# Normalising moved to GpSimd, and the last tile's steps redistributed, in an attention and FFN kernel

### What is the reference?

```python
T, D = 2048, 1024                    # per core: x is [T, D]
q, k, v = x @ Wq + bq, x @ Wk + bk, x @ Wv + bv
logits = where(causal, -inf, q @ k.T)            # key after query is masked
read = (softmax(logits, axis=queries) / 32) @ v  # softmax over the query axis
x = layernorm(x + (x + read))
s = x @ Win + bin_                               # [T, 64]
g = einsum('tmh,mh->tm', relu(s[..., None] * W1 + b1), W2) + b2   # 16 hidden per m
z = layernorm(x + (g @ Wout + bout))
```

### Which lines change?

GpSimd does the second normalising of tiles 0 to 11 and of the second half of tile 15, each as one tensor_scalar; ScalarE's queue issues the store of that half. Tile 15's relus go four to ScalarE and four to VectorE, so a second column of the offset matmul (four one-column matmuls more) gives tile 15 its own bias, and the order of its FFN matmuls follows. Tile 14's sum over the FFN output runs in two halves, one ahead of tile 15's scaled copy `sev(15)` and one behind it. At the start the eighth cast of the first block is done in two halves of 256 columns, and the matmuls of tokens 256 and up wait for the second.

```diff
@@ -114,7 +114,7 @@
     b1x = sbl("b1x", [128, 8], F32)
     bin2 = sbl("bin2", [128, 1], F32)
     b2c = sbl("b2c", [M, 1], F32)
-    b2x = sbl("b2x", [M, 1], F32)
+    b2x = sbl("b2x", [M, 2], F32)
     nb1 = sbl("nb1", [128, 8], F32)
     b1h = sbl("b1h", [128, 8], BF16)
     bqkv = sbl("bqkv", [128, 24], BF16)
...
@@ -251,6 +252,8 @@
                     for i in range(4):
                         if kc == 0 and b == 0 and i == 3:
                             t.wait_ge(aBv, 1)
+                        if kc == 7 and b == 0 and vt == 0 and i == 2:
+                            t.wait_ge(vX0, 9)
                         if kc == 0 and b >= 1:
                             t.wait_ge(vV, 8 * (b - 1) + 4 * vt + i + 1)
                         ins = vmm(4 * b + i, vt, kc, i)
@@ -387,7 +390,10 @@
             v.tensor_copy(bvrh, bvrf).then_inc(vBr, 1)
             for kc in range(NDC):
                 v.wait_ge(sX0[kc], 16)
-                v.tensor_copy(xT3[:, kc, 0:512], x0f[:, kc * 512:(kc + 1) * 512]).then_inc(vX0, 1)
+                for c in range(0, 512, 256 if kc == 7 else 512):
+                    w = 256 if kc == 7 else 512
+                    v.tensor_copy(xT3[:, kc, c:c + w],
+                                  x0f[:, kc * 512 + c:kc * 512 + c + w]).then_inc(vX0, 1)
             v.wait_ge(aBv, 1)
 
             for n in range(32):
@@ -483,7 +489,7 @@
             for kc in range(NDC):
                 s.dma_start(out=x1f[:, kc * 512:(kc + 1) * 512],
                             in_=xt_h[1, kc, :, :]).then_inc(sX1[kc], 16)
-            s.wait_ge(vX0, 8)
+            s.wait_ge(vX0, 9)
             s.dma_start(out=winf, in_=win_h).then_inc(sWin, 16)
             s.dma_start(out=w1c[:, :], in_=w1c_h).then_inc(sFb, 16)
             s.dma_start(out=b1c[:, :], in_=b1c_h).then_inc(sFb, 16)
@@ -523,6 +529,16 @@
         def _(g):
             g.wait_ge(pU, 1)
             g.dma_start(out=w2d[:, :], in_=w2d_h).then_inc(sFfn, 16)
+            for it in range(12):
+                g.wait_ge(vNm2, it + 1)
+                g.wait_ge(aRs2, it + 1)
+                g.tensor_scalar(xsl(it), xsl(it), nmean[:, 16 + it:17 + it],
+                                rstd[:, 16 + it:17 + it], ALU.add, ALU.mult).then_inc(gZ, 1)
+            g.wait_ge(vBn, 7)
+            g.wait_ge(vMv, 3)
+            g.wait_ge(aRt, 3)
+            g.tensor_scalar(xsl(15)[:, 512:1024], xsl(15)[:, 512:1024], mv[:, 2, 0:1],
+                            rstd[:, 31:32], ALU.subtract, ALU.mult).then_inc(gZ, 1)
 
         @block.tensor
         def _(t):
@@ -633,11 +649,11 @@
                 ins.then_inc(pO, 1)
 
             def ffn_g_last(it):
-                for n, k in enumerate((0, 5, 1, 6, 2, 7, 3, 4)):
-                    if k < NRA:
+                for n, k in enumerate((0, 4, 1, 5, 2, 6, 3, 7)):
+                    if k < NRA - 1:
                         t.wait_ge(aH, NRA * it + k + 1)
                     else:
-                        t.wait_ge(vH, (8 - NRA) * it + k - NRA + 1)
+                        t.wait_ge(vH, (8 - NRA) * it + k - NRA + 2)
                     ins = t.matmul(g15_ps, w2d[:, k * 128:(k + 1) * 128],
                                    HT[:, (it % 2) * D + k * 128:(it % 2) * D + (k + 1) * 128],
                                    start=(n == 0), stop=(n == 7))
@@ -649,6 +665,9 @@
             for k in range(NRA, 8):
                 ins = t.matmul(ps[:, BANK7:BANK7 + 1], w2d[:, k * 128:(k + 1) * 128], b1h[:, k:k + 1],
                                start=(k == NRA), stop=(k == 7))
+            for k in range(NRA - 1, 8):
+                ins = t.matmul(ps[:, BANK7 + 1:BANK7 + 2], w2d[:, k * 128:(k + 1) * 128],
+                               b1h[:, k:k + 1], start=(k == NRA - 1), stop=(k == 7))
             ins.then_inc(pB2, 1)
             for s in range(LATE):
                 for c in range(NCH[s]):
@@ -780,13 +799,13 @@
                     v.wait_ge(pO, it - 1)
                 v.tensor_scalar(gTs[0:M, (it % 2) * 128:(it % 2) * 128 + 128],
                                 (g15_ps if it == 15 else g_ps)[0:M, :],
-                                b2x[:, 0:1], None, ALU.add).then_inc(vG, 1)
+                                b2x[:, it // 15:it // 15 + 1], None, ALU.add).then_inc(vG, 1)
 
             def vrelu(it):
                 v.wait_ge(pT, it + 1)
                 if it >= 2:
                     v.wait_ge(pG, it - 1)
-                for k in range(NRA, 8):
+                for k in range(NRA - it // 15, 8):
                     v.tensor_scalar(HT[:, (it % 2) * D + k * 128:(it % 2) * D + (k + 1) * 128],
                                     s2_ps, w1c[:, k:k + 1], nb1[:, k:k + 1],
                                     ALU.mult, ALU.max).then_inc(vH, 1)
@@ -805,6 +824,19 @@
                 v.wait_ge(vZp, it + 1)
                 v.tensor_scalar(nmean[:, 16 + it:17 + it], ysum[:, 16 + it:17 + it], -1.0 / D,
                                 None, ALU.mult).then_inc(vNm2, 1)
+
+            def zsum_half(it, h):
+                v.wait_ge(pO, it + 1)
+                v.scalar_tensor_tensor(half(xsl(it), h), half(xsl(it), h), rstd[:, it:it + 1],
+                                       half(pair(SLOT["o", it]), h), ALU.mult, ALU.add,
+                                       accum_out=ysum[:, 16 + it + h:17 + it + h]
+                                       ).then_inc(vZp, 1)
+
+            def zmean_halves(it):
+                v.wait_ge(vZp, it + 2)
+                v.tensor_scalar(nmean[:, 16 + it:17 + it], ysum[:, 16 + it:17 + it],
+                                ysum[:, 17 + it:18 + it], -1.0 / D,
+                                ALU.add, ALU.mult).then_inc(vNm2, 1)
 
             def half(a, h):
                 return a[:, h * 512:(h + 1) * 512]
@@ -844,13 +876,8 @@
                 v.tensor_scalar(half(xsl(it), h), half(xsl(it), h), mv[:, 2, 0:1],
                                 rstd[:, 16 + it:17 + it], ALU.subtract, ALU.mult).then_inc(vZ, 1)
 
-            def norm2(it):
-                v.wait_ge(aRs2, it + 1)
-                v.tensor_scalar(xsl(it), xsl(it), nmean[:, 16 + it:17 + it],
-                                rstd[:, 16 + it:17 + it], ALU.add, ALU.mult).then_inc(vZ, 1)
-
             v.wait_ge(pB2, 1)
-            v.tensor_tensor(b2x[:, :], b2c[:, :], ps[0:M, BANK7:BANK7 + 1],
+            v.tensor_scalar(b2x[:, :], ps[0:M, BANK7:BANK7 + 2], b2c[:, 0:1], None,
                             ALU.add).then_inc(vB1, 1)
             v.wait_ge(vB1, 4)
             for s in range(LATE):
@@ -867,8 +894,6 @@
                     smax(s, 1)
                 if s == LATE - 1:
                     gev(s - 3)
-                if s >= 4:
-                    norm2(s - 4)
                 if 3 <= s < LATE - 1:
                     gev(s - 3)
                 scale(s)
@@ -899,16 +923,16 @@
             resid_part(15, 1, 512, 384)
             resid_part(15, 2, 896, 128)
             moments(1, 3, 5)
+            zsum_half(14, 0)
             sev(15)
+            zsum_half(14, 1)
             vrelu(15)
-            zsum(14)
+            zmean_halves(14)
             gev(15)
-            zmean(14)
             zpre_half(15, 0)
             zpre_half(15, 1)
             moments(2, 2, 7)
             norm2_half(15, 0)
-            norm2_half(15, 1)
 
         @block.scalar
         def _(a):
@@ -971,7 +995,7 @@
                 a.wait_ge(pT, it + 1)
                 if it >= 2:
                     a.wait_ge(pG, it - 1)
-                for k in range(NRA):
+                for k in range(NRA - it // 15):
                     a.activation(HT[:, (it % 2) * D + k * 128:(it % 2) * D + (k + 1) * 128],
                                  st_ps, AF.Relu, bias=b1x[:, k:k + 1],
                                  scale=w1c[:, k:k + 1]).then_inc(aH, 1)
@@ -1007,6 +1031,9 @@
             stat2(14)
             norm2(14)
             root(2, 31)
+            a.wait_ge(gZ, 13)
+            a.dma_start(out=z_h[15 * 128:16 * 128, 512:1024],
+                        in_=xsl(15)[:, 512:1024]).then_inc(sZst, 16)
 
         @block.sync
         def _(s):
@@ -1016,15 +1043,14 @@
                             ).then_inc(sXs[it], 16)
             for it in range(NT):
                 if it == NT - 1:
-                    for h in range(2):
-                        s.wait_ge(vZ, it - 2 + h)
-                        s.dma_start(out=z_h[it * 128:(it + 1) * 128, h * 512:(h + 1) * 512],
-                                    in_=xsl(it)[:, h * 512:(h + 1) * 512]).then_inc(sZst, 16)
+                    s.wait_ge(vZ, 1)
+                    s.dma_start(out=z_h[it * 128:(it + 1) * 128, 0:512],
+                                in_=xsl(it)[:, 0:512]).then_inc(sZst, 16)
                     break
                 if it >= NT - 4:
                     s.wait_ge(aZ, it - 11)
                 else:
-                    s.wait_ge(vZ, it + 1)
+                    s.wait_ge(gZ, it + 1)
```

(3 more changed lines are left out.)

### What did one profiled run look like?

How to read it: one execution, slowest core, us unless ns; L and a number is a source line. 1 busy time by engine, 2 the same in 40 slices (tenths; PEclk the granted TensorE clock), 3 DMA queues, 4 the chain that set the end, 5 groups by cost and what they waited for, 6 DMA issues and landing times.

```text
span 319.5 us, 5932 instructions; the slowest of 8 cores (316.7 to 319.5 us)
## 1 busy us (share of the span) xinstructions
PE 297.6 (93%) x2069; PEld 150.6 (47%) x2069; DVE 156.5 (49%) x374; ACT 153.3 (48%) x331; POOL 18.7 (6%) x35
## 2 busy tenths in 40 slices
PE   3769999999999999999999999999999999999950
PEld 0224444444457456445554555554554555555530
DVE  1243333342010004355656966864664676768764
ACT  4347100000422230544767677576655776766753
POOL 0003990000000000000000000000000000000000
PEclk9999999999999999999999999999999999999975
DMA  6999999999700692000000321330231231111113
GB/s 161 318 318 286 155 157 166 163 162 163 120 2 2 170 294 98 0 0 2 1 2 0 132 93 47 128 128 36 103 131 69 68 131 69 67 68 66 69 66 132
DMA packets 16255, 34.68 MB, mean 109 GB/s; under 512 B 2465, under 2 KB 4513, under 8 KB 16226
## 3 DMA queue, kind: packets, MB, share of 16 engines
q1 hardware_dynamic: 10016, 25.44, 23.7%
q0 software_dynamic: 6208, 8.86, 19.1%
q10 hardware_dynamic: 2, 0.00, 0.0%
HBM read 34.76 MB, written 8.39 MB: 135 GB/s over the span
## 4 chain that ended last, share of the span: by engine, by line
PE 89%; DMA 3%; SPq 3%; DVE 1%; issue 1%; ACT 1%; DVEq 0%; ACTq 0%
PE ps L544 18%; PE ps L588 17%; PE ps L235 15%; PE ps L560 13%; PE ps L278 9%; PE ps L358 4%; DMA Kp_sb<-wv 3%; PE ps L628 2%; PE ps L618 2%; SPq L476 1%; PE ps L371 1%; SPq L478 1%; PE ps L601 1%; PE ps L572 1%; PE ps L576 1%
## 5 line engine op out<-in xcount | busy, mean ns | idle before, releaser
L235 PE MATMUL ps<-wv_sb,xT_sb 128*128 128x512 bf16 x256 | 59.3, 392 | 6.2 <-DVE xT_sb L390 3.9
L544 PE MATMUL ps<-xT_sb,Kp_sb 128*128 128x512 bf16 (+3 forms) x320 | 62.1, 347 | 0.0
L588 PE MATMUL ps<-V_sb,P_sb 128*128 128x512 bf16 x256 | 61.3, 379 | 0.0
L235 PEld LDWEIGHTS ps<-wv_sb,xT_sb 128*128 128x128 bf16 x256 | 24.9, 99 | 41.0 <-issue 13.9
L560 PE MATMUL ps<-xT_sb,B_sb 128*128 128x512 bf16 x192 | 43.4, 379 | 0.0
L544 PEld LDWEIGHTS ps<-xT_sb,Kp_sb 128*128 128x128 bf16 x320 | 29.2, 98 | 27.3 <-issue 0.7
L975 ACT ACTIVATE HT_sb<-ps,b1x_sb,w1c_sb 128x128 bf16<-128x128 f32 x80 | 29.7, 460 | 25.2 <-PE ps L612 25.2
L467 ACT ACTIVATE B_sb<-ps 128x1024 bf16<-128x1024 f32 x8 | 7.9, 1026 | 60.3 <-PE ps L278 60.3
L396 DVE TENSOR_TENSOR V_sb<-ps,bvb_sb 128x512 bf16<-128x512 f32 x32 | 19.9, 683 | 33.1 <-PE ps L235 33.1
L588 PEld LDWEIGHTS ps<-V_sb,P_sb 128*128 128x128 bf16 x256 | 23.9, 98 | 25.0
L920 ACT ACTIVATE P_sb<-ps,eb_sb 128x1024 bf16<-128x1024 f32 (+7 forms) x24 | 20.7, 863 | 22.4 <-DVE eb_sb L724 22.3
(11 more groups left out here) (112 smaller groups left out, 259.0 us busy)
## 6 DMA issues: line engine op xcount, KB each, us to landing
xs_sb<-x SPq DMA_DIRECT2D x16, 512.0 KB, 4.6
z<-xs_sb SPq DMA_DIRECT2D x15, 512.0 KB, 2.8
Kp_sb<-wv SPq DMA_DIRECT2D x16, 256.0 KB, 9.7
P_sb<-xt SPq DMA_DIRECT2D x16, 256.0 KB, 10.0
xT_sb<-xt POOLq DMA_DIRECT2D x8, 256.0 KB, 9.9
wkT_sb<-wkT POOLq DMA_DIRECT2D x8, 256.0 KB, 21.3
wqT_sb<-wqT POOLq DMA_DIRECT2D x8, 256.0 KB, 22.2
P_sb<-wvT POOLq DMA_DIRECT2D x1, 2048.0 KB, 41.9
```

The source lines that it names most:

```text
L235: return t.matmul(ps[:, k * 1024 + vt * 512:k * 1024 + vt * 512 + 512], xT[:, kc * T + tt * 128:kc * T + tt * 128 + 128], wv[:, kc * D + v ...
L544: ins = t.matmul(ps[:, BASE[k] + s0:BASE[k] + s0 + sw], Kp[:, kc * T + jc * 128:kc * T + jc * 128 + 128], xT[:, kc * T + i0 + s0:kc * T + ...
L588: ins = t.matmul(ps[:, k * 1024 + vt * 512:k * 1024 + vt * 512 + 512], P[:, o:o + 128], V[:, jc * VS + vt * 512:jc * VS + vt * 512 + 512], ...
```

### How long did it take before?

| | before |
|---|---|
| time, median of 3 runs | 320.12 us (320.06 to 320.56) |
| the profiled execution | 321.04 us |
| its span, slowest core | 319.5 us (cores 316.7 to 319.5) |
| PE busy | 297.6 us (93%) |
| DVE (VectorE) busy | 156.5 us (49%) |
| ACT (ScalarE) busy | 153.3 us (48%) |
| POOL (GpSimd) busy | 18.7 us (6%), 35 instructions |
| DVE normalising of tiles 0 to 11 (L849) | 12 of 813 ns, 9.8 us busy, 16.0 us idle ahead of them |

### What did the forecast say?

TensorE was taken to bound the middle, so only start and tail could move the end. Start zero, relus 0.2 us won, stores 0 to 0.3 won, end ±0.3: about minus 0.2 in 320.12, giving 319.9 us, 8 in 10 between 319.2 and 320.7.

### What happened to the run time?

Run time went up by 0.62%.

The changed kernel takes 322.09 us (321.48 to 322.72, 6 runs) where the kernel before takes 320.15 us beside it: a ratio of 1.0062, 95% interval 1.0047 to 1.0077. It is slower by 1.9 us. The profiled execution took 321.87 us, with a span of 320.3 us on the slowest core.

The account below looks back on a forecast made before the run.

Parts of the forecast that it names:

- The step that failed: End: GpSimd's second half of tile 15, started with VectorE's first, ends between 315.9 and 316.6 us: minus 0.3 to plus 0.3 us.
- The strongest rival in the prediction: End: GpSimd and VectorE hinder each other over SBUF, last halves run one after the other; 320.9 us, chance 0.17.
- The middle: Middle: TensorE is the limit and doesn't wait on the normalising, so lifting twelve 0.81 us normalisings off VectorE buys nothing.
- four one-column matmuls: Before the scores: four extra one-column matmuls cost about 0.2 us, cancelling the start's gain.
- four relus on each engine and tile 14's sum in halves: Tail: ScalarE ends 0.37 us sooner, but VectorE's four relus end near 309.15 rather than 309.31 us: 0.2 us won.
- VectorE's relus were to be pushed back: Tail: the second half of tile 14's sum pushes VectorE's relus from 307.48 to about 307.75 us.
- That tile 14 is stored sooner: Tail: tile 14, stored some 0.8 us sooner, may free the queues for the last stores: 0 to 0.3 us won.
- the halved cast: Start: half of the eighth cast (0.43 us) releases two value matmuls about 0.2 us sooner.

### Why was the prediction wrong?

The prediction was 319.9 us, with a 57% chance of no change, and the kernel took 322.09, 1.9 us more than before. The main cause is one instruction: GpSimd's normalising of the second half of tile 15, which subtracts and then multiplies, takes 2.35 us on the path that sets the end, where VectorE's two halves together took 1.00 us. With that part alone added to the kernel before, the stretch from the last moments to the end of the last normalising went from 2.00 to 3.41 us and the time to 1.0028 of the kernel before (1.0006 to 1.0050); with that part alone taken out of the changed kernel, the stretch was 2.00 us again and the time 0.9997 of the kernel before (0.9974 to 1.0020), where the whole change had 1.0062.

The step that failed is the size of that term. The prediction put GpSimd's half between VectorE's 0.50 us and double that and a start-up, so that it would end 0.3 us sooner to 0.3 us later than VectorE's second half did. It ended 1.4 us later. The bound was taken from another engine, with no row of GpSimd behind it, as if an operation had one price on an engine whatever it computes. The runs show that it has not: with an add of the negated mean in place of the subtract, same columns, same neighbour, GpSimd took 1.04 us; and twelve operations of 1024 columns in the middle went from 1.20 to 3.79 us when only add became subtract. With the add the term would have been about what was forecast: the last normalising ended 2.11 us after the moments began, 0.11 us later than on VectorE. Even so the kernel gained nothing over the one before: with the add form it took 1.0020 of its time (0.9999 to 1.0041), with 0.39 us lost in the middle and 3.54 us instead of 3.03 from the last normalising to the end; the latter is not explained.

The Trainium skill, GPSIMD Engine Reference, section 3, measures an add of two tensors at 1.96 times VectorE's time. No run here has that operation. The form here that adds, one tensor with a mean and a factor per row, came out near it for 512 columns beside VectorE (1.04 us to 0.55, 1.9 times) and below it for 1024 (1.20 us to 0.81, 1.5 times); the subtract form took 4.3 times (2.35 us) and 4.7 times (3.79 us), so the page's ratio does not carry over to it, and the measurement decides.

The strongest rival in the prediction, that GpSimd and VectorE hinder each other over SBUF, named the right instruction for a lesser reason. With VectorE's half held back until GpSimd was done, GpSimd's half still took 2.07 us; so the neighbour costs it 0.28 us, and costs VectorE nothing (0.55 us either way). The Trainium skill, SBUF - State Buffer, section "Who interferes with whom", has such a pair exclude each other; the 0.28 us fit that in direction, and are less than the 0.48 us for which VectorE's half still ran once GpSimd's had begun.

The middle, from GpSimd's load of the last weights to the end of the last attention read, was forecast at zero, apart from 0.2 us for four one-column matmuls that the start would give back. It cost 0.40 us. With all normalising back on VectorE it cost 0.14, for the matmuls and whatever else is left of the change there. The other quarter of a microsecond is a wait of TensorE at tile 13's scores, for a sum that VectorE finished later, after a gap of 0.2 us that the trace puts down to issue. GpSimd's work is not the cause: with one-column operations in VectorE's list at the twelve places, behind the same waits, and GpSimd at work as before, the wait was gone (200.69 us). So it hangs on what VectorE's list looks like after twelve entries are taken out: the kernel before has a gap of 0.40 us, where it delays nothing that TensorE waits for. What makes the gap is open. In all seven of the profiled kernels that have such a gap, an 8 KB transfer on an instruction queue (q14) starts 0.7 to 1.6 us after the gap opens, on every core; the kernel with the one-column operations has such a transfer and no gap. This points to the loading of instructions, and no run tests it.

The tail ahead of the moments was right in its number, and partly by luck: four relus on each engine and tile 14's sum in halves were to win 0.2 us, and won 0.18 (9.07 to 8.89 us). The halves fitted better than forecast: VectorE's relus were to be pushed back by about 0.3 us and began beside ScalarE's (at 307.40 and 307.37), so that, counted from the last attention read, the last relu ended 0.35 us sooner than before; but the matmuls over the relus ended only 0.17 us sooner. That tile 14 is stored sooner was to win up to 0.3 us at the stores; with the last half on VectorE the stores took 3.03 us, as before, so no gain shows.

At the start the halved cast was to win 0.2 us: the first sums of the values began 1.06 us after the eighth cast started, where it was 1.19, so it won 0.13 there. The stretch up to the load of the last weights differs by 0.35 us between the two profiles the other way, and this is not the change's as far as the runs tell: on one other chip it took 103.17 us with the old start and 102.67 with the new one.

The forecast's own sum was loose: its terms, taken at the middle of their ranges, add up to minus 0.35 us, and to the minus 0.2 that it states only with nothing won at the stores. The terms other than GpSimd's did come out as a small gain: with all normalising left on VectorE, the rest of the change took 0.9976 of the time before (0.9955 to 0.9997).

The measured sum: 1.41 for the last normalising, 0.40 for the middle, 0.09 at the stores, less 0.18 in the tail, is 1.72 us; with the 0.35 of the start, 2.07 us. That is for the medians of the cores in two profiled executions; the times of the slowest core differ by 1.94 us.

### What carries over to other kernels?

Price an operation for GpSimd by a row of the same operation on GpSimd, or else bound it widely, above all where it is the last before a store: moving half a microsecond of VectorE's work could win at most that, and it lost 1.4 us, more than all the rest of the change won. Where a subtract must go to GpSimd, try adding a negated value, made by another engine while it waits. And work moved off an engine that bounds nothing buys nothing: twelve normalisings less (9.8 us of VectorE) won TensorE no time, and cost it 0.25 us through the place of a gap in VectorE's list.

### What did the runs show of the hardware?

- On GpSimd a normalising of 128 x 1024 fp32 took 1.20 us as add and multiply and 3.79 us as subtract and multiply, on the same operands. For 512 columns it was 1.04 us and 2.35 us beside VectorE, and 2.07 us for the subtract alone. Each of GpSimd's times agrees to 0.02 us over the eight cores. VectorE took 0.81 us for 1024 columns as an add and 0.55 for 512 as a subtract.
- Between 110 and 300 us VectorE has one gap that the trace puts down to issue, in front of the same instruction on all eight cores: 0.40 us ahead of a scaled copy before, where nothing waits for it. With twelve instructions taken out of the list it was 0.20 us, ahead of a residual, where TensorE waits for what follows, and cost 0.25 us; with one-column instructions in their places it was gone.
